# Attention values and row sums from one product with 64-column blocks, the sums moved by the logarithm, and an output projection of two products

**Profiler page.** How to read it: one execution, slowest core, us unless ns; L and a number is a source line. 1 busy time by engine, 2 the same in 40 slices (tenths; PEclk the granted TensorE clock), 3 DMA queues, 4 the chain that set the end, 5 groups by cost and what they waited for, 6 DMA issues and landing times.

```text
span 702.9 us, 21397 instructions
## 1 busy us (share of the span) xinstructions
PE 645.8 (92%) x7018; PEld 575.7 (82%) x7019; DVE 426.4 (61%) x1539; ACT 339.5 (48%) x900; POOL 276.6 (39%) x442
## 2 busy tenths in 40 slices
PE   7999999999597999999899999759999999999953
PEld 4999999999465777777677777659999999999941
DVE  5247777777754777778777786533444444444436
ACT  1355555555243655655565564553333333333417
POOL 8046666666300143322223332422434434444420
PEclk7599999999788999999999999889999999999977
DMA  7999992000686576777766651046767767767545
GB/s 217 195 204 210 199 202 55 0 0 0 145 204 145 139 175 163 189 173 170 172 159 172 170 139 36 29 153 211 233 229 235 245 228 238 240 229 235 183 163 211
DMA packets 136971, 117.66 MB, mean 167 GB/s; under 512 B 44396, under 2 KB 107636, under 8 KB 136932
## 3 DMA queue, kind: packets, MB, share of 16 engines
q1 hardware_dynamic: 130548, 107.83, 60.0%
q0 software_dynamic: 4320, 8.92, 4.3%
q10 hardware_dynamic: 2064, 0.40, 0.3%
HBM read 39.99 MB, written 37.50 MB: 110 GB/s over the span
## 4 chain that ended last, share of the span: by engine, by line
PE 72%; DMA 9%; SPq 6%; DVE 6%; issue 3%; ACT 3%; POOL 0%; ACTq 0%; DVEq 0%; POOLq 0%
PE bank L1036 18%; PE bank L1044 9%; PE bank L774 6%; DMA stack<-nm_T 4%; PE bank L755 3%; PE bank L895 2%; PE bank L856 2%; PE bank L879 2%; PE bank L859 2%; PE bank L882 2%; PE bank L899 2%; SPq L450 2%; PE bank L800 2%; PE bank L811 2%; DMA stack<-scr 2%
## 5 line engine op out<-in xcount | busy, mean ns | idle before, releaser
L1036 PE MATMUL bank<-xeT,w_now 128*128 128x128 f32 x1136 | 141.0, 278 | 0.0
L1036 PEld LDWEIGHTS bank<-xeT,w_now 128*128 128x128 f32 x1136 | 135.1, 195 | 0.0
L1495 DVE TENSOR_REDUCE mx<-bank 128x4 f32<-128x512 f32 x128 | 86.5, 686 | 49.4 <-PE bank L859 48.4
L1658 DVE TENSOR_TENSOR hid<-sg,bank 128x512 f32<-128x512 f32 x71 | 48.8, 688 | 97.2 <-PE bank L1036 95.8
L337 POOL TENSOR_TENSOR spare_pool<-minus_half 1x1 f32<-1x1 f32 x87 | 15.9, 183 | 213.3 <-DVE slot_i L1565 107.8
L1198 ACT ACTIVATE pT<-bank 128x512 f32<-128x512 f32 x128 | 72.3, 591 | 46.1 <-PE bank L882 45.9
L674 POOL DMA_INDIRECT parts<-y_out,part_i x71 | 69.8, 983 | 31.4 <-issue 30.2
L1044 PE MATMUL bank<-w_all,hid 128*128 x568 | 75.1, 275 | 0.7 <-DVE y_out L1665 0.7
L655 POOL DMA_INDIRECT slots<-row,slot_i x64 | 62.7, 980 | 19.5 <-issue 19.2
L1044 PEld LDWEIGHTS bank<-w_all,hid 128*128 128x128 f32 x568 | 69.1, 192 | 0.9 <-issue 0.9
L1291 ACT ACTIVATE xeT<-bank 128x128 f32<-128x128 f32 x71 | 19.7, 278 | 95.9 <-PE bank L1017 95.9
(11 more groups left out here) (258 smaller groups left out, 1499.6 us busy)
## 6 DMA issues: line engine op xcount, KB each, us to landing
w_now<-w_all SPq DMA_DIRECT2D x71, 512.0 KB, 3.3
stack<-scr SPq DMA_DIRECT2D x192, 96.0 KB
slots<-pad_rows SPq DMA_DIRECT2D x8, 2145.0 KB, 27.8
xs_in<-slots SPq DMA_DIRECT2D x71, 65.0 KB, 2.7
y_in<-parts SPq DMA_DIRECT2D x16, 256.0 KB, 5.2
scr<-qk_part SPq DMA_DIRECT2D x16, 192.0 KB
scr<-qk_part SPq DMA_DIRECT2D x32, 96.0 KB
x_nat<-in_x_dram SPq DMA_DIRECT2D x8, 256.0 KB, 7.4
```

The source lines that it names most:

```text
L1036: last = pe.matmul(b[:, c * P:(c + 1) * P], w_now[q][:, k, c * P:(c + 1) * P], xeT[q][:, :], start=True, stop=True)
L1495: nc.vector.tensor_reduce(mx[j][:, HG * g:HG * g + HG], bank[2 + g % 2][:, :].rearrange("p (h k) -> p h k", h=HG), AX_X, ALU.max).then_inc ...
L1658: nc.vector.tensor_tensor(hid[q % 2][:, :], sg[q % 2][:, :], bank[2][:, :], ALU.mult).then_inc(m_hid, 1)
```

**Old kernel.**

| | before |
|---|---|
| median of 3 runs | 701.91 us (693.75 to 704.66) |
| profiled execution's own time | 704.7 us |
| its span | 702.9 us |
| PE busy | 645.8 us (92%) |
| PEld busy | 575.7 us (82%) |
| DVE busy | 426.4 us (61%) |
| ACT busy | 339.5 us (48%) |
| POOL busy | 276.6 us (39%) |
| PE's share of the chain that ended last | 72% |

**Reference program.**

```python
xq, xk, xv = (proj(q, wq), proj(k, wk), proj(v, wv))      # 16 heads of 8 features
scores = jnp.einsum('bhqd,bhkd->bhqk', xq, xk) / math.sqrt(HD)
scores = jnp.where(causal[None, None], scores, -jnp.inf)
probs = jax.nn.softmax(scores.astype(jnp.float32), axis=-1)
out = jnp.einsum('bhqk,bhkd->bhqd', probs, xv)
out = out.transpose(0, 2, 1, 3).reshape(bsz, seqlen, DM)
return jnp.einsum('bsd,ed->bse', out, wo)
```

**Change tried.**

`v_pad` gets blocks of 64 columns for each head instead of 40: 8 columns of values, 24 of zeros, 8 of ones, 24 of zeros. One product for each head then gives its values (32 output partitions) and its row sums (the next 32). Two heads go to the two halves of the output partitions, and the other two groups to other columns of the bank. `Ln` is done in two parts that write the sums down 32 partitions; `Exp` and `normalise` work on 256 columns instead of 128. The projection weights are in `wo_two`, with zero rows, and `out_proj` is two products that accumulate. GpSimd makes five more constants.

```diff
-        ones_pad = sb("ones_pad", [P, HG * VW])
+        wo_two = sb("wo_two", [P, 2, D])
-        v_pad = [[sb(f"v_pad{p}{j}", [P, HG, HG * VW]) for j in range(2)] for p in range(2)]
+        v_pad = [[sb(f"v_pad{p}{j}", [P, HG, HG * 64]) for j in range(2)] for p in range(2)]
-        att = [sb(f"att{j}", [P, P]) for j in range(2)]
-        inv = [sb(f"inv{j}", [P, P]) for j in range(2)]
+        att = [sb(f"att{j}", [P, 2 * P]) for j in range(2)]
+        inv = [sb(f"inv{j}", [P, 2 * P]) for j in range(2)]
+        ln_sum = [sb(f"ln_sum{j}", [P, 2 * P]) for j in range(2)]
...
+            const(wo_two[:, :, :], [], 0.0)
...
-            const(ones_pad[:, :], [], 0.0)
-            const(ones_pad[:, :].rearrange("p (q c) -> p q c", c=VW)[:, :, 0:HD], [], 1.0)
...
                     const(v_pad[p][j][:, :, :], [], 0.0)
+                    const(v_pad[p][j][:, :, :].rearrange("p g (q c) -> p (g q) c", c=64)[:, :, 32:32 + HD], [], 1.0)
+            for j in range(2):
+                const(ln_sum[j][:, :], [], 0.0)
...
-                for q in range(HG):
-                    for g in range(HG):
-                        pe.matmul(bank[6][32 * g:32 * g + 32, 0:P], v_pad[p][j][:, g, 32 * q:32 * q + 32],
-                                  pT[j][:, g, q * P:(q + 1) * P], start=(q == 0), stop=(q == HG - 1))
-                for q in range(HG):
-                    for g in range(HG):
-                        last = pe.matmul(bank[6][32 * g:32 * g + 32, P:2 * P], ones_pad[:, 32 * q:32 * q + 32],
-                                         pT[j][:, g, q * P:(q + 1) * P], start=(q == 0), stop=(q == HG - 1))
+                for b in range(2):
+                    for q in range(HG):
+                        for g in (2 * b, 2 * b + 1):
+                            half = 64 * (g % 2)
+                            last = pe.matmul(bank[6][half:half + 64, b * P:(b + 1) * P], v_pad[p][j][:, g, 56 * q:56 * q + 64],
+                                             pT[j][:, g, q * P:(q + 1) * P], start=(q == 0), stop=(q == HG - 1))
...
-                pe.matmul(bank[7][:, 0:D], att[j][:, :], wx_T["wo"][:, :], start=True, stop=True).then_inc(o2_ps, 1)
+                for b in range(2):
+                    last = pe.matmul(bank[7][:, 0:D], att[j][:, b * P:(b + 1) * P], wo_two[:, b, :], start=(b == 0), stop=(b == 1))
+                last.then_inc(o2_ps, 1)
...
+            for g in range(HG):
+                last = nc.scalar.activation(wo_two[64 * (g % 2):64 * (g % 2) + 32, g // 2, :], bank[4][32 * g:32 * g + 32, 3 * P:4 * P], ACT.Copy)
+            last.then_inc(s_wTr, 1)
...
-                nc.scalar.activation(inv[j][:, :], bank[6][:, P:2 * P], ACT.Ln).then_inc(lnz, 1)
+                for half in (0, 64):
+                    last = nc.scalar.activation(ln_sum[j][half:half + 32, :], bank[6][half + 32:half + 64, 0:2 * P], ACT.Ln)
+                last.then_inc(lnz, 1)
                 act.wait_ge(lnz, m + 1)
-                nc.scalar.activation(inv[j][:, :], inv[j][:, :], ACT.Exp, scale=-1.0).then_inc(inv_r, 1)
+                nc.scalar.activation(inv[j][:, :], ln_sum[j][:, :], ACT.Exp, scale=-1.0).then_inc(inv_r, 1)
...
-                nc.vector.tensor_tensor(att[j][:, :], bank[6][:, 0:P], inv[j][:, :], ALU.mult).then_inc(an_r, 1)
+                nc.vector.tensor_tensor(att[j][:, :], bank[6][:, 0:2 * P], inv[j][:, :], ALU.mult).then_inc(an_r, 1)
```

More of the change, by code:

```diff
@@ L33 @@
 NEG = -30000.0
-POOLN = 5 * 2 + 2 + 4 + 4 + 4 + 4 + 2
-POOL1 = 18
+POOLN = 5 * 2 + 2 + 4 + 4 + 4 + 4 + 2 + 5
+POOL1 = 18 + 1
 PREP = 24
@@ L175, in build @@
         NMAX = 2
-        VW = 32 + HD
         KROWS = NPART * NPART * HD
@@ L1134, in second_part @@
                 nc.scalar.activation(part_of_qk(p, 1), rest_of_qk, ACT.Copy).then_inc(q_st, 1)
-            for k, name in enumerate(("wq", "wk", "wv", "wo")):
+            for k, name in enumerate(("wq", "wk", "wv")):
                 act.wait_ge(s_wT, 4)
@@ L1185, in copy_v @@
                 for j in range(2):
-                    last = nc.scalar.activation(v_pad[p][j][:, :, :].rearrange("p g (q c) -> p g q c", c=VW)[:, :, :, 0:HD],
+                    last = nc.scalar.activation(v_pad[p][j][:, :, :].rearrange("p g (q c) -> p g q c", c=64)[:, :, :, 0:HD],
                                                 bank[0][:, j * P:(j + 1) * P].rearrange("p (g q d) -> p g q d", g=HG, d=HD), ACT.Copy)
```

**Predicted.** TensorE was taken to set the pace, busy 47.48 of 50 us; 7 us of projection plus 5 us of ScalarE delay, less some 2 us filled into idle time, is 10 us on 701.9: 711.5 us, range 703 to 723 us.

**Outcome.** Run time went up by 2.1%.

The changed kernel takes 712.06 us (median of 4 runs, 708.73 to 717.49), beside 697.83 us for the kernel before (median of 4, 693.50 to 704.66). The ratio is 1.0208, with a 95% interval of 1.0155 to 1.026: slower by 11 to 18 us. Medians are of all runs of a kernel, while ratios and intervals are of its fast runs, as some runs fell in a slower state of the chip, so the two can differ. The profiled execution took 717.49 us, its span is 715.7 us.

What follows compares the result with a forecast made beforehand.

Steps and rivals of the forecast that it cites:

- likeliest class: Whole kernel time: a change within 2%, given a chance of 0.64.
- milder rival: ScalarE's and the projection's delays also reach the maxima's DMA, counting fully in both halves: about 718 us; no chance of its own.
- The products cost the same: Values and row-sum products on TensorE: 16 of 64 columns, two abreast, take 1.74 us, against twice 0.87 us.
- strongest rival: 64-column blocks not side by side: 3.5 us instead of 1.74, some 765 us; slower by over 2% overall had 0.33.
- The second projection product: Output projection on TensorE: one more product of 0.22 us per sequence, 7 us over 32 sequences.
- The delay by ScalarE: Row-sum inversion about 0.5 us longer, ahead of the `x2T` copy; about 0.3 us per pair reaches TensorE, 5 us over 16.
- VectorE's wider product in slack: VectorE's multiplication by the inverted sums: about 0.1 us more, hidden in slack.
- Some 2 us filled into idle time: TensorE's idle time was to take some 2 us off the 7 + 5 us added.
- the constants made at the start: Added constants at the kernel's start: under 1 us.

**Why the prediction was right, and which of its terms were not.**

The prediction was 711.5 us, in a range of 703 to 723 us; the time is 712.06 us. That the two figures all but agree is luck: the growth foreseen was 9.6 us on 701.9 us, and the growth measured is 14.2 us on 697.83 us. One more run put the median of the kernel before 4.1 us lower, and the growth was foreseen 4.6 us too small. Its likeliest class was a change within 2%, and the ratio of 1.0208 (1.0155 to 1.026) lies on that bound and does not decide it. The direction was right, and so were the products, the price of the projection and the path by ScalarE's copy. Two terms were too small, one too large, one was missing, and they partly cancelled. A milder rival, at about 718 us, had ScalarE's and the projection's delays reach the maxima's transfer and count fully in both halves. Its 16 us are nearer to the measured growth than the 10 foreseen, but its mechanism did not come: TensorE's waits for transfers between 228 and 430 us fell from 5.1 to 2.4 us, and the half with j = 1 grew by 0.16 us where the other grew by 0.91 us.

**The main cause** is ScalarE's longer inversion of the row sums. It stands ahead of the copy of `x2T`, for which the router's product waits on an already full TensorE, in one half of each pair. The copy started 2.53 us after the values product before and 3.24 us after the change, 0.71 us later, and TensorE now idles 0.45 us ahead of the router's product. With two logarithms and an exponential of 256 columns put alone into the old kernel, the copy came 0.51 us later, the half grew from 8.53 to 9.00 us, and the whole time was 704.23 beside 695.99 us (ratio 1.0157, 1.0095 to 1.022). With the inversion at its old length in the changed kernel the copy came 0.60 us earlier and the half fell by as much, from 9.44 to 8.84 us: 0.60 of the 0.91 us. The whole time of that kernel doesn't show this return (707.08 beside 695.99 us for the kernel before, ratio 1.02, 1.0149 to 1.0251; its four runs lie between 699.99 and 711.97 us), so the cause is shown for the half, and how much of it reaches the whole time stays open. The order of the queue is only part of it: with the copy moved ahead of the long inversion the half was 9.16 us, 0.28 us less, since the inversion then came later and VectorE and the projection waited for it.

**The products cost the same** (predicted: eight turns of two, 1.74 us, as two sets of four abreast at 0.87 us). Right: the block takes 1.98 us where it took 1.95 us. One after another, 16 at 0.22 us would be 3.5 us, so the strongest rival, with 765 us (its 56 us and the other 10 on 701.9 us are rather 768), did not come about. The 64-column products with the rest at its old length gave a ratio of 1.0011 (0.9972 to 1.0049) and a half with j = 0 of 8.62 us, 0.09 us over the 8.53 us before. This, about 1.4 us over 16 pairs, the prediction did not have: the copy of `x2T` started 0.11 us later with them. The Trainium skill, in "TensorEngine Tiling (Array Packing)", section "Tiling Modes", lists two tiles of 128 rows and 64 columns and four of 32 columns; by that rule both forms fill the array, and the trace agrees with it.

**The second projection product** (predicted: 0.22 us in each of 32 halves, 7 us). The price was right, the place only half right: alone in the old kernel it made the half with j = 0 0.23 us longer and the other 0.07 us; that is 0.30 us for a pair, 5 us in all, and the whole time showed none of it (ratio 0.9991, 0.9944 to 1.0038). In the other half TensorE had 0.25 us of idle time, room for most of it.

**The delay by ScalarE** (predicted: about 0.5 us longer, of which 0.3 us for a pair reach TensorE, 5 us in all). This term was mis-sized most. The copy is late by 0.71 us, 0.11 us of it with the new products and 0.60 us by ScalarE's longer instructions, and nearly all of a delay arrives: in the old kernel two more logarithms of 128 columns made the copy 0.36 us late and cost 0.32 us, and the inversion of 256 columns made it 0.51 us late and cost 0.45 to 0.47 us; in the changed one 0.60 us cost 0.60 us. Over 16 pairs that is 9.6 us. The prediction took 0.2 us off as slack, though the copy's end and the modelled start of the product lay 0.13 us apart in its row; in a stretch where TensorE was busy for 8.53 of 8.53 us there was next to none to be had. The 0.71 us are 0.48 us of logarithms, 0.10 us of the wider exponential and 0.13 us in that the copy no longer starts before the exponential has ended. Why it doesn't is open: it was so in all traces with the new products where the copy stands behind the exponential, also with short instructions, and in none of those of the old kernel and its variants. The Trainium skill, in "ScalarE: Activation LUTs", section "What ACT_TABLE_LOAD costs", says that activations back to back overlap by about 93 ns; the old kernel's trace shows 0.10 us at this place, the changed one's none.

**VectorE's wider product in slack** (predicted: 0.1 us more, hidden). Probably wrong in the half with j = 1: the projection waits there for its operand, and this wait went up from 1.7 to 3.5 us in all. The multiplication started at the same distance from the values product as before (3.71 and 3.72 us) and took 0.41 us for 0.28. With only the inversion shortened that half kept its new length of 6.90 us beside 6.75 us before (6.68 us in other pairs). Of this 0.15 us the second projection product makes 0.07 us, and it alone raised the wait to 2.5 us. About 0.08 us are left for the multiplication, 1.3 us in all; no run had it alone, so this is a remainder and not shown.

**Some 2 us filled into idle time.** About the size, for another reason: an undisturbed pair grew by 0.60 + 0.09 + 0.30 + 0.08 = 1.07 us (inversion, products, projection, remainder), the mean pair by 0.91 us, since the slower changed kernel waits less for its transfers (2.4 us in place of 5.1 us). The terms give 17.1 us less 2.6 us, some 14.5 us. The first scores came 1.0 us later in the changed kernel's trace, but the traces scatter by more than that there (182.1 to 188.8 us), so the constants made at the start have no price of their own here.

**What to carry to other kernels.**

Packing small products into wider column blocks saved instructions here, not array time, as the narrow ones already ran side by side; look at the pace of a block (16 products in 0.87 us against 0.22 us for one) before counting on a gain. What the new layout asks of the engines behind it is then the price: list for each engine the instructions that stand in its queue behind the ones made longer, and ask which of them a full engine waits for. Measure such a change by the repeating half or turn in which the limiting engine has no idle time: there 0.1 us could be told apart, where whole times scattered by 10 us.

**What the runs showed of the hardware.**

A logarithm of 256 columns on 32 partitions was no cheaper than on 128. Two on 32 partitions, written to other partitions than they were read from, took 0.76 us, 0.38 us each one after the other; two on 128 took 0.66 us, as the second started before the first had ended. Two of 128 columns on 128 partitions, back to back, took 0.44 us, less than twice the 0.28 us of one.

Weight loads of float32 had a median of 0.110 us for 32 columns and 0.137 us for 64, and 0.192 us for 128 in the experts' products; in the block of 64 columns 32 records ran in 1.97 us, 0.062 us each, so the loads ran beside the products and beside one another.

A good part of the difference between traces came before the attention. In the traces of the kernels before and after, the mean granted clock of the first 170 us was 0.92, and the first scores came at 187.8 and 188.8 us; in that of the products alone it was 1.00, the higher of the two levels throughout, and they came at 182.1 us, though nothing in that stage differs from the changed kernel. That is 6.7 us, about half of the effect studied here.
